# Order of up and down matmuls in the last feed-forward stage: four ups, then both down bursts

## What was changed

The four up steps of the next group now stand together ahead of both down bursts. Before, two ups and one down burst alternated. In the first quad at one group, the two extra gate spreads stay each ahead of a down burst. Nothing is changed on the other engines.

```diff
@@ -872,12 +872,12 @@
                 for g in range(E1):
                     if not (first and g <= GATES_LATE):
                         gates(q, g)
+                    for n in range(4 * g + 4, 4 * g + 8):
+                        if n < len(MOE_STEPS):
+                            up(q, n)
+                        elif not last:
+                            up(q + 1, n - len(MOE_STEPS))
                     for c in range(2):
-                        for n in range(4 * g + 4 + 2 * c, 4 * g + 6 + 2 * c):
-                            if n < len(MOE_STEPS):
-                                up(q, n)
-                            elif not last:
-                                up(q + 1, n - len(MOE_STEPS))
                         if first and g == GATES_LATE:
                             gates(q, 1 + c)
                         down(q, g, c)
```

## What the kernel has to compute

```python
B, L, D, H, E = (16, 256, 64, 256, 8)        # tokens of the 16 images
gate_logits = xf @ Wg + bg
top_w, top_i = jax.lax.top_k(gate_logits, 2)
top_w = jax.nn.softmax(top_w, axis=-1)
w_dense = jnp.sum(jax.nn.one_hot(top_i, E) * top_w[..., None], axis=1)
out = jnp.zeros_like(xf)
for e in range(E):
    h = jax.nn.gelu(xf @ W1[e] + b1[e], approximate=False)
    out = out + w_dense[:, e:e + 1] * (h @ W2[e] + b2[e])
```

## The kernel as it stood

| what | value |
|---|---|
| median of 3 runs | 585.6 us (585.34 to 588.5) |
| span of the profiled execution | 592.2 us |
| PE, matmul busy | 555.9 us (94%) |
| ACT busy | 288.1 us (49%) |
| DVE busy | 313.9 us (53%) |
| chain that ended last, PE's share | 85% |
| chain: the down line (L851) and the up line (L835) | 10% each |
| a down burst of the first quad starts at | 439.62 us of the profiled span |
| PE and ACT busy in 479 to 516 us | 37.00 and 23.39 of 37.00 us |
| granted TensorE clock in 479 to 552 us | 1.00 |

### Its profile

The page is one execution under the profiler, slowest core; times in us unless marked ns, Lnnn a source line. Parts: engine busy times, 40 slices in busy tenths (PEclk is TensorE's granted clock), DMA queues, the critical chain, the costliest instruction groups (busy, mean ns, idle before and its releaser), DMA issues.

```text
span 592.2 us, 9227 instructions
## 1 busy us (share of the span) xinstructions
PE 555.9 (94%) x3246; PEld 324.6 (55%) x3246; DVE 313.9 (53%) x524; ACT 288.1 (49%) x551; POOL 32.2 (5%) x45
## 2 busy tenths in 40 slices
PE   7989999999999979669999999999998999999996
PEld 4857768863545556455555655555763444444441
DVE  1566772638454557946666666667466322332223
ACT  2145552363343358954444444442378656666653
POOL 1000200000010002610000000000000000000000
PEclk9989998979999988869999999999979999999998
DMA  8200000000000000000000000000000000000000
GB/s 315 89 1 2 0 0 1 1 0 1 1 0 1 1 0 1 1 1 1 2 0 0 0 0 0 1 1 1 1 2 0 1 12 7 0 18 0 17 2 18
DMA packets 3067, 7.36 MB, mean 12 GB/s; under 512 B 225, under 2 KB 2401, under 8 KB 2913
## 3 DMA queue, kind: packets, MB, share of 16 engines
q1 hardware_dynamic: 3040, 7.00, 3.2%
HBM read 5.95 MB, written 1.05 MB: 12 GB/s over the span
## 4 chain that ended last, share of the span: by engine, by line
PE 85%; ACT 6%; DVE 5%; issue 3%; DMA 0%; ACTq 0%; DVEq 0%; SPq 0%
PE PS L792 12%; PE PS L835 10%; PE PS L851 10%; PE PS L629 5%; PE PS L686 5%; PE PS L780 4%; PE PS L402 4%; PE PS L393 4%; PE PS L407 3%; PE PS L774 3%; PE PS L652 3%; PE PS L621 3%; PE PS L637 3%; PE PS L456 2%; PE PS L489 2%
## 5 line engine op out<-in xcount | busy, mean ns | idle before, releaser
L1455 DVE TENSOR_TENSOR sq<-PS,Z 128x512 f32<-128x512 f32 x144 | 92.8, 686 | 56.5 <-ACT Z L1096 50.9
L1137 ACT ACTIVATE arena<-PS,W 128x512 f32<-128x512 f32 x128 | 78.6, 692 | 11.5 <-PE PS L835 11.4
L792 PE MATMUL PS<-sq,IK 128*64 128x256 f32 x576 | 78.9, 395 | 2.9 <-DVE X L1468 1.4
L835 PE MATMUL PS<-X,parts_mem 128*128 128x512 f32 (+1 forms) x256 | 80.9, 440 | 0.1
L1534 DVE SCALAR_TENSOR_TENSOR arena<-PS,W,arena 128x512 f32<-128x512 f32 x32 | 24.0, 751 | 91.7 <-PE PS L851 88.9
L851 PE MATMUL PS<-arena,W 128*64 128x512 f32 x256 | 69.0, 618 | 1.3 <-ACT arena L1137 0.8
L835 PEld LDWEIGHTS PS<-X,parts_mem 128*128 128x128 f32 x256 | 47.5, 196 | 33.7 <-ACT arena L1137 25.6
L1058 ACT ACTIVATE IK<-PS 128x320 f32<-128x320 f32 x64 | 25.9, 412 | 76.9 <-PE PS L686 76.7
L792 PEld LDWEIGHTS PS<-sq,IK 128*64 128x64 f32 x576 | 35.5, 137 | 29.4 <-issue 15.9
L1096 ACT ACTIVATE Z<-PS 128x512 f32<-128x512 f32 x72 | 42.8, 594 | 17.5 <-PE PS L774 17.5
L780 PE MATMUL PS<-arena,s 128*128 (+1 forms) x288 | 44.1, 277 | 0.0
(11 more groups left out here) (175 smaller groups left out, 743.3 us busy)
## 6 DMA issues: line engine op xcount, KB each, us to landing
W<-pack SPq DMA_DIRECT2D x1, 1598.0 KB, 13.2
X<-x SPq DMA_DIRECT2D x4, 256.0 KB, 4.0
out<-X SPq DMA_DIRECT2D x4, 256.0 KB, 2.2
W<-pack SPq DMA_DIRECT2D x1, 972.0 KB, 8.7
W<-pack SPq DMA_DIRECT2D x1, 776.0 KB, 10.1
s<-sel SPq DMA_DIRECT2D x1, 640.0 KB, 13.6
W<-pack SPq DMA_DIRECT2D x1, 611.5 KB, 6.8
W<-pack SPq DMA_DIRECT2D x1, 192.0 KB, 2.5
```

What stands on the lines that cost most here:

```text
L792: last = mm(PS[i * C:(i + 1) * C, 7, u * NPX:(u + 1) * NPX], IK[:, u, i, h, k * C:(k + 1) * C], M[:, s, i, h, :], start=(k == 0 and h == 0 ...
L835: last = mm(bank(UP_BANKS[n % 4]), mw1p[:, part, at:at + P], quad(X2[:, i, :], q), start=(part == 0), stop=(part == 1))
L1137: fn(H[:, n % 8, :], bank(UP_BANKS[n % 4]), ACT.Gelu, bias=w("mb1")[:, 2 * e + c:2 * e + c + 1])\
L1455: tt(M[:, s, i, :, :], bank(2 + 2 * s + i).rearrange("r (h n) -> r h n", h=HALF), bc(hx[:, s, i, :], 1, HALF), ALU.mult).then_inc(v_M, 1)
```

## Forecast, written ahead of the run

TensorE was taken to bound the last stage. A loss of 8.5 us in 23 groups of quads 1 to 3, less 2.5 us in the first quad, gave +6 us and 591.5 us, range 587 to 596.

## On the chip

Run time went up by 1.4%.

| | before | after |
|---|---|---|
| median of the timed runs | 587.05 us (585.34 to 588.69, 4 runs) | 595.98 us (593.51 to 599.65, 4 runs) |
| span of the profiled execution | 592.2 us | 595.9 us |
| last stage, first up to the last store of the output | 157.90 us | 163.80 us |

The ratio is 1.0144, with a 95% interval of 1.0073 to 1.0216: the kernel is slower by 8.9 us, and the interval allows 4.3 to 12.7 us. The stage in the two traces gives 5.90 us of it. Medians here are over all executions, and ratios with their intervals leave out those more than 1.5% above the fastest of the same kernel. The interval rests on four executions of each kernel. In the 25 later ones the kernel before had a median of 593.41 us, to which 595.98 us is only 2.6 us more, so the size of the slowdown is better read from the traces.

A forecast was written before the change was run, and what follows sets the result against it.

The forecast's parts named there:

- TensorE bounds the stage, and ScalarE has time to spare: Last stage, quad 1: TensorE takes 4.39 us per group; ScalarE works 0.60 and 2.42 us, then waits 1.49 us.
- The saved turns: Each group of the last stage: one turn from downs to ups and one back removed, 0.4 us saved where nothing waits.
- The third and fourth Gelu run from 0.92 us after the group's start: Quads 1 to 3, ScalarE: both Gelus stand behind the gate's copy, about 0.6 us each, the fourth ending near 2.19 us.
- A group of quads 1 to 3 would take 4.76 us: Quads 1 to 3: last up waits until 2.24 us, then 0.66, 1.01 and 0.85; 0.37 us longer, 8.5 us in 23 groups.
- two ups behind a wait: TensorE: time from two ups that follow a wait to the next burst, taken as 0.66 us from the profile before.
- The first quad would give back 2.5 us: First quad: copy ahead of all four Gelus, no wait in steady groups, five save 0.4 us each; 2.5 us taken off.
- the start was said to cancel nearly: First quad: around its start, gains and losses were to nearly cancel; no size was given.
- The sum was +6 us: Whole kernel: 8.5 us lost in quads 1 to 3, 2.5 us taken off for the first quad, giving 591.5 us.
- The strongest rival: Quads 1 to 3: two ups and both downs need only about 2.1 us, group stays 4.4 us, 583 us; no separate chance.

## Afterwards

### Why the prediction was right

The main cause of the slowdown is a wait that the new order laid bare: in three of four quads TensorE's last two ups of a burst wait for Gelus that ScalarE runs only behind the copy of the gate, and both down bursts stand behind them. With TensorE's new order untouched, and only that copy put behind those two Gelus, ahead of the next four, the kernel took 578.73 us, a ratio of 0.9803 (0.9694 to 0.9913) to the kernel before, and the changed kernel had been 1.44% slower than the one before. The wait costs 0.71 us in each of 23 groups, 16.3 us in all, against about 7.8 us (23 x 0.34) that the saved turns give back in the same groups.

- **TensorE bounds the stage, and ScalarE has time to spare.** Held for the kernel before: ScalarE waited 1.49 us per group for the next gate spread. After the change it waited 1.86 us and was no busier, but in quads 1 to 3 its order then set the length of a group, as the next steps foresaw.
- **The saved turns were sized at 0.4 us a group.** A little high. Where nothing waits a plain group fell from 4.40 to 4.06 us, which is 0.34: the gate spread and all ups take 2.19 us in place of 1.24 + 1.13, and the downs 1.87 in place of two times 1.01. The Trainium skill, in "TensorEngine Tiling (Array Packing)", section "Key Properties", says that a change of tiling mode drains TensorE. Ups use 128x128 tiles here and downs 128x64, and the trace agrees in that a turn there and back costs 0.34 us; no run here separates a drain from other start-up.
- **The third and fourth Gelu run from 0.92 us after the group's start, since the copy of the gate stands ahead of them.** Held to the hundredth: 477.48 against a group start of 476.56.
- **A group of quads 1 to 3 would take 4.76 us, 0.37 us more, and 8.5 us in 23 groups.** Measured: 4.77 us, and 8.45 us over the 23 groups. The downs were to start at 2.90 us and started at 2.89. This worked because the row used for "two ups behind a wait" (0.66 us to the next burst) was taken from a place where an up had really waited, and not from one where they stream. The row is that of one up step, two matmuls, and not of two steps; the sum used it for one step, the last of the burst, and there it measured 0.66 us again.
- **The first quad would give back 2.5 us.** Mis-sized: it gave 1.66. Five groups at 0.4 us make 2.0, and the other 0.5 had no term: the start was said to cancel nearly. Its five steady groups gave 1.7 us (22.86 us before, 21.14 after) and its start gave nothing (21.05 and 21.11). A part of the start was lost to the clock, told below: in the kernel that runs this order in the first quad and two ups behind both downs in the others, the clock did not fall there, the start took 19.96 us and the whole first quad 41.09 us, 2.82 us less than before. So 2.5 us is near what the order gives where the clock holds.
- **The sum was +6 us, to 591.5.** The stage grew by 5.90 us in the traces, or by 6.8 without a matmul pair at the end that ran at a lower clock before. The timed median rose by 8.9 us, to 595.98, 0.02 us inside the upper edge of what had been allowed, and that it fell inside was luck. Part of the distance to 591.5 is that the kernel before had a median of 587.05 us over the four runs, not 585.6. The other 2 to 3 us of the timed difference are in no row of the stage; the interval of 4.3 to 12.7 us holds the trace's figure, and the kernel before alone spread over 585.43 to 599.98 us in 25 runs. Much of such scatter lies ahead of the stage, in code that the change leaves alone: in the traces of the six kernels the stage began anywhere from 422.61 to 432.25 us. So they may be scatter, and that is left open.
- **The strongest rival, a group that stays at 4.4 us with 583 us in all,** needed the last up and both downs to fit in 2.1 us behind the fourth Gelu. From its end at about 2.19 us to the end of the group it took 2.6 us: the up, the turn and 1.87 us of downs.

Two more runs bound the cause. With the same move of the copy in the kernel before, the 23 groups took 106.32 us as ever, so the place of the copy costs nothing by itself. With two ups moved behind both down bursts, and ScalarE untouched, a plain group took 4.29 us and not 4.77, though the number of turns is that of the changed kernel. That the long bursts cost nothing by themselves is shown by the run that moved the copy: its TensorE order is the changed one, and its groups took 4.06 us.

### What to carry to other kernels

When work of one engine is put into longer bursts, walk through the order of the engine that feeds it: a burst pulls its last members forward, and each needs its partner's result earlier than it did. Find what stands ahead of that result in the partner's fixed order, and whether that thing waits for the burst's own start; such a loop sets a floor that no saved start-up can lower. Here the fix lay on the other engine: one copy put two Gelus later turned 1.4% slower into 2% faster.

### What the runs showed of the hardware

Two short waits early in the stage were followed by a fall of the clock. Changed kernel, by windows: busy time of each engine, then the granted TensorE clock, DMA share and GB/s.

```profile
437.00:439.00 2.00, 1.31 (x4) 0.60 (x4) 1.25 (x4) 1.98 (x4) 0.00 (x0) 1.00 0.00 0
439.00:441.00 2.00, 1.21 (x4) 0.80 (x4) 0.00 (x0) 1.95 (x5) 0.00 (x0) 0.81 0.00 0
441.00:443.00 2.00, 2.00 (x6) 0.54 (x6) 0.00 (x0) 1.98 (x4) 0.00 (x0) 0.50 0.00 0
443.00:445.00 2.00, 2.00 (x17) 0.82 (x14) 0.00 (x0) 1.95 (x4) 0.00 (x0) 0.84 0.00 0
```

TensorE had waited 0.42 and then 1.14 us for a Gelu; the clock then stood at 0.50 in 441 to 443 us, its level of 1.2 GHz, and the next eight down matmuls took 2.97 us in place of 1.94.

```profile
439.80 1.80 PE L835 MATMUL PS<-X,parts_mem 128*128 128x512 f32 x4 [1.14 <-ACT arena L1137]
...
441.52 2.97 PE L851 MATMUL PS<-arena,W 128*64 128x512 f32 x8
```

In the kernel that has the changed order in the first quad, and two ups behind both downs in the others, the same place had waits of 0.21 and 1.14 us, and no slower burst followed:

```profile
433.24 1.31 PE L835 MATMUL PS<-X,parts_mem 128*128 128x512 f32 x4 [1.14 <-ACT arena L1142]
...
434.48 1.94 PE L851 MATMUL PS<-arena,W 128*64 128x512 f32 x8
```

The kernel with the gate's copy moved and the one with the change in the first quad alone have this order there too. After waits of 0.43 or 0.36 us and then 1.14 us they had the slower ups (1.80 us for two steps, in place of 1.31) and down bursts (2.94 and 3.01 us). So in three traces such waits were followed by some 1.5 us of slower work, and in one by none, while the 0.34 us gaps of the 23 groups never moved the clock from 1.00 in 479 to 552 us.

That is one source of scatter between executions, but not the largest. The six kernels have the same code ahead of the stage, and in their traces the stage began between 422.61 and 432.25 us. The two earliest, 422.61 and 424.43, did 583 and 548 matmuls in the first 100 us, the four others 507 to 509. What decides this was not tried.
